# Cross attention as one loop over 64 pairs of heads: keys made turned, values and projections between the score and value products

## The chip, the cores and the metric

One core of a Trainium2 chip (trn2). The number is the device time of one execution in microseconds (us). A pair below is a pair of heads, 128 of the 1024 inner columns.

## The reference, cut to what matters

A decoder layer on x (8 batches of 512 rows of 256) in three stages: self-attention, cross attention, a mixture of experts, each with a residual and a layer norm. The change touches only the cross attention: 16 heads of 64, 1024 context rows, the keys rotated by tables `cos` and `sin`.

```python
lat = layer_norm(latents, ln_lat_g, ln_lat_b)          # (8, 512, 256)
ctx = layer_norm(context, ln_ctx_g, ln_ctx_b)          # (8, 1024, 256)
q = lat @ Wq ; k, v = split(ctx @ Wkv)                 # 16 heads of 64
k = concatenate([k1 * cos - k2 * sin, k2 * cos + k1 * sin])   # halves of 32
attn = softmax(clip(q @ k.T * 0.125, -11.0, 11.0))     # (8, 16, 512, 1024)
x = _layernorm(x + (attn @ v).reshape(8, 512, 1024) @ Wo + bo)
```

## The kernel before

The three stages run one behind the other; `cross_attention` is the second. Each engine has its own program and runs it in order; engines wait for each other by semaphores, counted: `Slots` gives for every use of a PSUM bank the counts at which it is filled and drained. Matrices are split in a high and a low part (`_h`, `_l`), and a product takes three matmuls (`three_terms`).

The stage is a loop over batches (`Fori(0, S)`), and in it two groups `g` of four pairs. In a group:

- *Key and value tiles.* For each of eight tiles of 128 context rows TensorE multiplies keys and values of the four pairs (L872, twelve products of 512 columns, rows on the partitions). VectorE rotates the keys (L1112, L1119, L1124), ScalarE writes their high part (L1014), GpSimd their low part (L800), and TensorE turns both (`k_turn`, L909, eight turns of 128x128), so that columns lie on the partitions; ScalarE copies them to `KT` (L1032) and the values to `V` (L1010). The query of the first pair (L848) stands among the tiles.
- *Pairs.* A pair has four steps `j` of two units `a`, a unit being 128 keys of both heads. TensorE issues the scores of the next step (L836), then the values of this one (L950). Between them, for each unit: ScalarE takes the exponential (L1058), GpSimd clips it (L813), VectorE adds it up (L1203, L1206). Five places hold probabilities. At step 0 stand the sums of the pair before (L856, a product with ones, so that each head's sum lies on 64 partitions) and the next query. VectorE inverts the sums in four pieces (L1179), scales the output (L1186), splits it with ScalarE (L994, L1190).
- *End of the group.* Sums, the next first tile, the projection of the four pairs (L964), added to the residual (L1251). In the second group context rows of the next batch are normalised on VectorE (L1100) and turned (L881); latent rows are turned at the start of the batch (L898). The output is normalised on VectorE and stored by SP (L779).

Of the kernel before, what the change touches and what calls it, by code (L numbers as in the profile page):

```python
# [20 lines left out]
P = 128  # L21
# [7 lines left out]
EPS = 1e-5  # L29
# [550 lines left out]
def cross_attention(nc, x1_dram, context, cos, sin, lg, lb, cg, cb, bo, x2_dram, ident, identr, raw, loaded):  # L580
# [6 lines left out]
    HG, PG = H // 2, PAIRS // 2  # L587
    LO, HI = math.exp(-CLIP), math.exp(CLIP)
    with ExitStack() as ctx:
# [12 lines left out]
        cos_sb = sb("b_cos", [P, CT, HD // 2])  # L602
        sin_sb = sb("b_sin", [P, CT, 2, HD // 2])
# [4 lines left out]
        mhalf = sb("b_mhalf", [P, CT + NT])  # L608
        rows = sb("b_rows", [P, CT + NT, D])
# [3 lines left out]
        KT = [sb(f"b_KT_{n}", [P, PG, CTX], F32R) for n in "hl"]  # L613
# [3 lines left out]
        knat_at = nc.sbuf_base  # L617
        sb("b_knat_front", [P, 2 * B])
        fifth = sb("b_fifth", [P, 2 * B])
# [3 lines left out]
        probs = raw[:, 0:2, :].rearrange("p a n -> p (a n)").rearrange("p (s n) -> p s n", s=4)  # L623

        def unit(p, j, a):

            return (p * 4 + j) * 2 + a

        def place(u):

            n = (u + 2) % 5
            return probs[:, n, :] if n < 4 else fifth[:, :]

        krot = probs[:, 0, :].rearrange("p (a n) -> p a n", a=2)
        kswap = probs[:, 1, 0:HG * HD]

        knat = nc.alloc_sbuf_tensor_at("b_knat", [P, 2, 2 * B], F32R, offset=knat_at)[:, :, :]
        acc = sb("b_acc", [P, 2, 2, B])
        r = sb("b_r", [P, B])
        o = sb("b_o", [P, B])  # L640
        zc = sb("b_zc", [P, 512])
        zl = [probs[:, 3, 0:B], probs[:, 3, B:2 * B]]
        st = sb("b_st", [P, CT + NT, 6])
        mv = sb("b_mv", [P, CT + NT, 2])
        ve = sb("b_ve", [P, CT + NT])
        rs = sb("b_rs", [P, CT + NT])
        ps = ctx.enter_context(nc.psum_tensor("b_ps", [P, 8, 512], F32))

        Q0_AT = 5

        def cx_step(p):

            return 3 if p + 1 < PG else 1

        banks = {"A": 0, "B": 2, 4: 4, 5: 5, 6: 6, 7: 7}
        order = []
        for g in range(2):
            for t in range(CT):
                order.append((("kv", g, t), "BA"[t % 2] if t <= Q0_AT else "AB"[t % 2]))
                if g == 0 and t < KD:  # L660
                    order.append((("lx", t), 6 + t))
                if t == Q0_AT:
                    order.append((("q", g, 0), "B"))
                if t >= 2:
                    order += [(("kt", g, t - 2, a), 4 + 2 * (t % 2) + a) for a in range(2)]
            order += [(("s", g, 0, 0, a), "AB"[a]) for a in range(2)]
            order += [(("kt", g, CT - 2, a), 4 + a) for a in range(2)]
            for p in range(PG):
                for j in range(4):
                    if (p, j) != (PG - 1, 3):  # L670
                        pn, jn = (p, j + 1) if j < 3 else (p + 1, 0)
                        order += [(("s", g, pn, jn, a), "AB"[a]) for a in range(2)]
                    if (p, j) == (0, 0):
                        order += [(("kt", g, CT - 1, a), 6 + a) for a in range(2)]
                    if j == 0:
                        if p:
                            order.append((("sum", g, p - 1), 6))
                        if p + 1 < PG:
                            order.append((("q", g, p + 1), 7 if p else 5))
                        order.append((("o", g, p), 4 + p % 2))  # L680
                    if g == 1 and j == cx_step(p):
                        order.append((("cx", p), 7))
            order += [(("sum", g, PG - 1), 6), (("y", g, 0), 7), (("y", g, 1), 4)]
        slots = Slots(order, {"A": 2, "B": 2}, ("o", "cx"))
# [3 lines left out]
        consts_in = sem("b_consts_in")  # L688
        ctx_in = sem("b_ctx_in")
        lat_in = sem("b_lat_in")  # L690
        x1_in = sem("b_x1_in")
        cx_turned = sem("b_cx_turned")
        q_ready = sem("b_q_ready")
        var_ready = sem("b_var_ready")
        rstd_ready = sem("b_rstd_ready")
        normed = sem("b_normed")
# [3 lines left out]
        zl_ready = sem("b_zl_ready")  # L700
        rotated = sem("b_rotated")
        kh_ready = sem("b_kh_ready")
        knat_ready = sem("b_knat_ready")
        qh_ready = sem("b_qh_ready")
# [7 lines left out]
        stats_taken = sem("b_stats_taken")  # L712
        stored = sem("b_stored")

        def wait_filled(eng, key, b):
            eng.wait_ge(filled[slots.slot(key)], slots.filled(key, b))

        def wait_free(eng, key, b):
            eng.wait_ge(drained[slots.slot(key)], slots.free(key, b))

        def wait_drained(eng, key, b):
            eng.wait_ge(drained[slots.slot(key)], slots.drained(key, b))
# [11 lines left out]
        def drain(key, ins, n=1):  # L734
            ins.then_inc(drained[slots.slot(key)], n)

        def step(g, p, j):
            return (g * PG + p) * 4 + j
# [5 lines left out]
        ZB = 2 * KD  # L744
        ZN = ZB + KD
        ROWS = CT + NT
        NCONST = 4
        with nc.Block() as block:

            @block.sync  # L750
            def _(sp):
                sp.dma_start(rows[:, 0:CT, :], context[0].rearrange("(t p) d -> p t d", p=P)).then_inc(ctx_in, 16)
                sp.dma_start(rows[:, CT:ROWS, :], x1_dram[0].rearrange("(t p) d -> p t d", p=P)).then_inc(lat_in, 16)
                for half in (0, 1):
                    sp.dma_start(sin_sb[:, :, half, :], sin.rearrange("(t p) n -> p t n", p=P)).then_inc(consts_in, 16)
                sp.dma_start(cos_sb[:, :, :], cos.rearrange("(t p) n -> p t n", p=P)).then_inc(consts_in, 16)
# [5 lines left out]
                sp.dma_start(bo_sb[:, :], bo.partition_broadcast(P)).then_inc(consts_in, 16)  # L762

                def load(what, b):
                    dst, src, done = {"context": (rows[:, 0:CT, :], context, ctx_in),
                                      "latents": (rows[:, CT:ROWS, :], x1_dram, lat_in),
                                      "residual": (x1[:, :, :], x1_dram, x1_in)}[what]
                    sp.dma_start(dst, src[bass.ds(b, 1)].rearrange("a (t p) d -> p (a t) d", p=P)).then_inc(done, 16)

                with sp.Fori(0, S) as b:  # L770

                    sp.wait_ge(z_ready, ZB + b * ZN)
                    load("context", (b + 1) % S)
                    sp.wait_ge(stored, b * 16)
                    load("residual", b)
                    sp.wait_ge(z_ready, ZB + b * ZN + KD)
                    load("latents", (b + 1) % S)
                    sp.wait_ge(out_ready, (b + 1) * NT)
                    sp.dma_start(x2_dram[bass.ds(b, 1)].rearrange("a (t p) d -> p (a t) d", p=P), x1[:, :, :]  # L779
                                 ).then_inc(stored, 16)  # L780
# [40 lines left out]
            def scores(pe, b, g, p, j):  # L821
                n = g * PG + p
                for a in range(2):
# [3 lines left out]
                    if j == 0 and a == 0:  # L827
                        pe.wait_ge(q_ready, b * (2 * PG) + n + 1)
# [1235 lines left out]
```

## Time and profile before

| | us |
|---|---|
| median of 3 runs (3082.78 to 3089.83) | 3085.69 |
| the profiled execution | 3065.52 |
| its span, first to last instruction | 3063.8 |
| PE busy in the span (92%) | 2815.1 |
| DVE busy in the span (72%) | 2197.7 |
| POOL busy in the span (52%) | 1597.7 |
| ACT busy in the span (46%) | 1399.8 |

PE is TensorE (PEld its weight loads), DVE VectorE, ACT ScalarE, POOL GpSimd, SP the engine that issues most DMAs (SPq its queue). Times of the rows count from the start of the span. The cross attention takes the stretch from about 636 to 2481 us, which is eight batches of some 228 us. A matmul's duration runs from its start to its modelled end and overlaps with the next, so distances between starts tell what TensorE issues in a time.

### The profile page before, as it was taken

Reading aid. Unit: us, or ns where it says so; the run is one execution under the profiler, and the core shown is the slowest. Engines: PE = TensorE matmul, PEld = TensorE weight load, DVE = VectorE, ACT = ScalarE, POOL = GpSimd, SP = SyncE. Lnnn points to the kernel's source line nnn. Section 1 sums busy time; section 2 is a strip of 40 time slices with the busy share of each in tenths; the row PEclk is TensorE's granted clock in tenths of the full one; section 3 lists DMA queues with packets and bytes.
Section 4 is the critical chain, followed back from the end, with each engine's and each line's share of the span. In section 5 each row is a group of like instructions: output and inputs, shape, how many; then the busy total and the mean of one; then the engine's idle time right before and its main releaser. Section 6 shows DMA issues by size and latency. Waiting matters only on the chain. (4 is left out here: it accounts for less than half of the span.)

```text
span 3063.8 us, 53816 instructions
## 1 busy us (share of the span) xinstructions
PE 2815.1 (92%) x18280; PEld 1988.2 (65%) x18280; DVE 2197.7 (72%) x3383; ACT 1399.8 (46%) x2015; POOL 1597.7 (52%) x1053
## 2 busy tenths in 40 slices
PE   8999999969999999999999999999999969899996
PEld 6888888854654654554554554555455449899996
DVE  4555555558688688778778778778778774488886
ACT  3222222245544554554554554554554532366665
POOL 3222222217547547546546646645645616477885
PEclk9999999989999999999999999999999989999998
DMA  9000000020010010010010010010010024388886
GB/s 268 16 16 15 16 15 16 15 62 1 1 36 1 1 36 1 1 36 1 1 36 1 1 36 1 1 36 1 1 36 1 1 83 156 125 221 224 230 236 183
DMA packets 135358, 165.76 MB, mean 54 GB/s; under 512 B 14992, under 2 KB 105360, under 8 KB 135056
## 3 DMA queue, kind: packets, MB, share of 16 engines
q1 hardware_dynamic: 110752, 132.72, 13.5%
q0 software_dynamic: 14304, 18.75, 3.5%
q10 hardware_dynamic: 10000, 10.38, 1.4%
q8 instruction: 174, 2.85, 0.4%
q14 instruction: 128, 1.05, 0.1%
HBM read 115.92 MB, written 45.90 MB: 53 GB/s over the span
## 5 line engine op out<-in xcount | busy, mean ns | idle before, releaser
L813 POOL TENSOR_SCALAR raw<-raw 128x1024 f32<-128x1024 f32 x416 | 683.2, 1642 | 157.2 <-ACT raw L1058 131.8
L1058 ACT ACTIVATE raw<-b_ps 128x1024 f32<-128x1024 f32 x416 | 410.7, 1021 | 331.6 <-PE b_ps L836 323.6
L950 PE MATMUL b_ps<-raw 128*64 128x512 f32 x1664 | 427.7, 615 | 51.9 <-POOL raw L813 51.2
L1206 DVE TENSOR_TENSOR b_acc<-b_acc,raw 128x1024 f32<-128x1024 f32 x304 | 419.6, 1380 | 68.7 <-POOL raw L813 56.8
L800 POOL TENSOR_TENSOR b_knat<-raw,b_knat 128x512 fp32r<-128x512 f32 x128 | 165.2, 1291 | 426.2 <-ACT b_knat L1014 426.2
L1666 PE MATMUL c_ps<-c_xT_l,c_w_h 128*128 128x256 f32 x1504 | 307.6, 288 | 0.5 <-DVEq L1908 0.5
L950 PEld LDWEIGHTS b_ps<-raw 128*64 128x64 f32 x1664 | 95.4, 135 | 276.7 <-POOL raw L813 162.8
L836 PE MATMUL b_ps<-b_QH,b_KT_h 64*128 64x512 f32 x1024 | 235.5, 456 | 24.1 <-ACT raw L1058 24.1
L836 PEld LDWEIGHTS b_ps<-b_QH,b_KT_h 64*128 64x128 f32 x1024 | 96.9, 185 | 238.9 <-issue 185.9
L1179 DVE RECIPROCAL b_r<-b_ps 128x128 f32<-128x128 f32 x256 | 238.5, 942 | 16.7 <-PE b_ps L856 16.7
L1666 PEld LDWEIGHTS c_ps<-c_xT_l,c_w_h 128*128 128x128 f32 x1504 | 245.6, 194 | 1.8 <-DVEq L1908 0.7
L273 POOL TENSOR_TENSOR a_Pe<-a_Sc,a_same 128x2048 f32<-128x2048 f32 x32 | 117.7, 3679 | 231.1 <-DVE a_Sc L518 157.8
L836 PE MATMUL b_ps<-b_QL,b_KT_h 64*128 64x512 f32 x1024 | 203.6, 393 | 0.0
L1545 POOL TENSOR_TENSOR c_w_l<-c_raw,c_w_h 128x1024 fp32r<-128x1024 f32 x82 | 167.5, 2062 | 68.3 <-ACT c_w_h L1717 68.3
L836 PE MATMUL b_ps<-b_QH,b_KT_l 64*128 64x512 f32 x1024 | 203.1, 392 | 0.0
L502 DVE TENSOR_REDUCE a_Sc<-a_ps 128x32 f32<-128x512 f32 x128 | 80.9, 684 | 149.6 <-PE a_ps L331 149.6
L813 POOL TENSOR_SCALAR b_fifth<-b_fifth 128x1024 f32<-128x1024 f32 x96 | 146.2, 1522 | 71.5 <-ACT b_fifth L1058 66.4
L1666 PE MATMUL c_ps<-c_xT_l,c_w_l 128*128 128x256 f32 x624 | 177.3, 284 | 0.0
L1112 DVE TENSOR_TENSOR raw<-b_ps,b_cos 128x512 f32<-128x512 f32 x129 | 88.8, 689 | 111.1 <-PE b_ps L872 111.1
L1740 ACT ACTIVATE c_hT_h<-c_hid 128x512 fp32r<-128x512 f32 x110 | 69.5, 632 | 190.1 <-DVE c_hid L1906 190.0
L1567 POOL DMA_INDIRECT c_ys<-c_yr,c_goal_u x78 | 130.5, 1673 | 48.6 <-DMA c_ys<-c_yr,c_goal_u 29.5
L1010 ACT ACTIVATE raw<-b_ps 128x512 f32<-128x512 f32 x129 | 77.2, 598 | 162.4 <-PE b_ps L872 162.1
(265 smaller groups left out, 7358.8 us busy)
## 6 DMA issues: line engine op xcount, KB each, us to landing
c_raw<-in_L_ffn_W_dram SPq DMA_DIRECT2D x117, 512.0 KB, 5.8
xs<-zeros ACTq DMA_DIRECT2D x1, 10140.0 KB, 54.6
c_xg<-xs SPq DMA_DIRECT2D x39, 260.0 KB, 6.7
b_rows<-in_ctx_dram SPq DMA_DIRECT2D x9, 1024.0 KB, 6.0
a_xt<-in_x_dram SPq DMA_DIRECT2D x72, 64.0 KB, 2.2
b_rows<-x SPq DMA_DIRECT2D x9, 512.0 KB, 5.3
x<-a_x1t SPq DMA_DIRECT2D x64, 64.0 KB, 1.9
b_x<-x SPq DMA_DIRECT2D x8, 512.0 KB, 5.0
```

What stands on the lines that cost most here:

```text
L273: pool.tensor_tensor(Pe[:, :, :].rearrange("p h (t b) -> p (h t) b", b=BI), Sc[:, t % 2].rearrange("p h t -> p (h t)").unsqueeze(2).broadc ...
L800: pool.tensor_tensor(nat[:, 1, :], krot[:, t % 2, :], nat[:, 0, :].bitcast(F32), ALU.subtract).then_inc(knat_ready, 1)
L813: pool.tensor_scalar(pr, pr, HI, LO, ALU.min, ALU.max).then_inc(clipped, 1)
L836: mm = pe.matmul(bank(key, hh), keys[own, p, t * P:(t + 1) * P], query[own, n % 2, :], start=(i == 0), stop=(i == len(terms) - 1))
L950: mm = pe.matmul(bank(key)[hh * HD:(hh + 1) * HD, :], V[:, t, (2 * p + hh) * HD:(2 * p + hh + 1) * HD], place(unit(p, j, a))[:, hh * B:(hh ...
L1058: ins = act.activation(place(unit(p, j, a)), both(key), ACT.Exp, scale=SCALE)
L1112: dve.tensor_tensor(krot[:, t % 2, :].rearrange("p (h n) -> p h n", n=HD // 2), bank(key).rearrange("p (h n) -> p h n", n=HD // 2), cos_sb ...
L1179: ins = dve.reciprocal(r[:, a * P:(a + 1) * P], bank(key)[:, a * P:(a + 1) * P])
L1206: dve.tensor_tensor(total, total, pr, ALU.add).then_inc(acc_ready, 1)
L1545: pool.tensor_tensor(WS[m][n % 2][1][:, cols], raw[:, n % 2, m, cols], WS[m][n % 2][0][:, cols].bitcast(F32), ALU.subtract).then_inc(w_rea ...
L1567: pool.indirect_dma_start(out=ys[:, :], out_offset=bass.IndirectOffsetOnAxis(ap=goal_u[:, j % 4, t:t + 1], axis=0), in_=yr[:, j % 2, t, :] ...
L1666: mm = pe.matmul(ps[:, 2 * s + m, (hb % 2) * T:(hb % 2 + 1) * T], lhsT, rhs, start=(a == 0), stop=(a == 3 * KD - 1))
```

## The change

All eight batches are written out as one sequence of 64 pairs (`ALL`), without a loop on the chip; n counts pairs, m is the pair within its batch, p within its group.

- *Keys.* They are made one pair ahead, with the columns of one pair on the partitions (weights as the stationary side, 512 context rows as the moving side): two jobs `("k", n + 1, half)`. No key is turned. For the rotation VectorE multiplies from PSUM by `cosT` into `turned` and by `sinT` into `swap_from` (`k_parts`); SP issues four DMAs that exchange blocks of 32 partitions, from `swap_from` to `swap_to` (`swap`); VectorE adds the two (`k_turned`); ScalarE writes the high part (`k_hi`), GpSimd the low part (`k_lo`). `KT` holds two pairs instead of four. The tables are loaded in four copies each and turned at the start.
- *Jobs.* `lump(n, j)` lists what TensorE does at steps 0 and 2 between scores and values: key halves, the next query, value tiles (four at step 2 of the last pair of a group, four at step 0 of the first pair of the next), the group's projection (at step 0 of the second pair of the next group), turned rows of the next batch (in pair 6). The jobs and the sums share two PSUM banks in turn. ScalarE reads values, queries and turned rows at the end of the odd step behind them.
- *Sums.* VectorE turns the sums in blocks of 32x32 (`sum_turned`), inverts sixteen columns and spreads them back with a second block transpose (`inverse`).
- *Norms.* Normalising rows and outputs moves from VectorE to ScalarE (`norm_rows`, `norm_out`), with a small VectorE instruction for the shift; statistics and GpSimd's powers are spread over pairs 0 to 3; the residual's bias is added in four pieces in pair 4. Store, row loads and the residual's load stand among the swaps on SP.
- Removed outside: the copy of the identity that the key turns used.

```diff
-                with pe.Fori(0, S) as b:
...
-                    def k_turn(g, t):
-                                                  knat[:, t % 2, at * P:(at + 1) * P], identr[:, :])
-                            ins = dve.reciprocal(r[:, a * P:(a + 1) * P], bank(key)[:, a * P:(a + 1) * P])
...
+        def lump(n, j):
+            b, m = divmod(n, PAIRS)
+            g, p = divmod(n, PG)
+            key = [("k", n + 1, j // 2)] if n + 1 < ALL else []
+            if j == 0:
+                query = [("q", n + 1)] if n + 1 < ALL else []
+                if p == 0:
+                    jobs = [("v", g, 4), ("v", g, 5)] + key + [("v", g, 6), ("v", g, 7)] + query
+                elif p == 1 and g:
+                    jobs = key + [("y", g - 1, 0), ("y", g - 1, 1)] + query
+                else:
+                    jobs = key + query
+                if m == PAIRS - 2 and b + 1 < S:
+                    jobs += [("cx", b + 1, 0), ("cx", b + 1, 1), ("lx", b + 1, 0), ("lx", b + 1, 1)]
+                return jobs
+            if p == PG - 1 and n + 1 < ALL:
+                return [("v", g + 1, 0), ("v", g + 1, 1)] + key + [("v", g + 1, 2), ("v", g + 1, 3)]
+            if m == PAIRS - 2 and b + 1 < S:
+                return key + [("cx", b + 1, 2), ("cx", b + 1, 3)]
+            return key
...
+                    for key in lump(n, j):
+                        order.append((key, 6 + side % 2))
+                        side += 1
+                if j == 0:
+                    order.append((("o", n), 4 + n % 2))
+                    if n:
+                        order.append((("sum", n - 1), 6 + side % 2))
+                        side += 1
+        order += [(("sum", ALL - 1), 6), (("y", GROUPS - 1, 0), 7), (("y", GROUPS - 1, 1), 5)]
...
+                def swap(n, half):
+                    wait_drained(sp, ("k", n, half))
+                    for q in range(4):
+                        src = q + 1 - 2 * (q % 2)
+                        sp.dma_start(swap_to[32 * q:32 * q + 32, :], swap_from[32 * src:32 * src + 32, :]
+                                     ).then_inc(swapped, 16)
...
+                for n in range(ALL):
+                    b, m = divmod(n, PAIRS)
+                    for half in range(2):
+                        if n + 1 < ALL:
+                            swap(n + 1, half)
+                        if (m, half) == (7, 0) and b + 2 < S:
+                            load_rows(b + 2)
+                        if (m, half) == (3, 0) and b:
+                            store(b - 1)
+                        if (m, half) == (3, 1) and b:
+                            load_residual(b)
...
+                def k_lo(n, half):
+                    m = 2 * n + half
+                    pool.wait_ge(kh_ready, m + 1)
+                    cols = slice(half * HALF, (half + 1) * HALF)
+                    pool.tensor_tensor(KT[1][:, n % 2, cols], turned[:, :], KT[0][:, n % 2, cols].bitcast(F32), ALU.subtract
+                                       ).then_inc(k_ready, 1)
...
+                for n in range(ALL):
+                    b, m = divmod(n, PAIRS)
+                    for j in range(4):
+                        for a in range(2):
+                            u = unit(n, j, a)
+                            wait_drained(pool, ("s", n, j, a))
+                            pool.tensor_scalar(place(u), place(u), HI, LO, ALU.min, ALU.max).then_inc(clipped, 1)
+                            if (j, a) == (0, 1) and n:
+                                k_lo(n, 1)
+                            if (j, a) == (2, 1) and n + 1 < ALL:
+                                k_lo(n + 1, 0)
+                            if m == 2 and (j, a) == (0, 1) and b:
+                                root(2 * b, ROWS, ROWS + NT)
+                            if m == 3 and (j, a) == (1, 1) and b + 1 < S:
+                                root(2 * b + 1, 0, ROWS)
+                            if m == 4 and j in (1, 3):
+                                bias(b, j - 1 + a)
...
+                    if (j, a) == (0, 0):
+                        pe.wait_ge(q_ready, n + 1)
+                        pe.wait_ge(k_ready, 2 * n + 1)
+                    if (j, a) == (2, 0):
+                        pe.wait_ge(k_ready, 2 * n + 2)
...
+                for n in range(ALL):
+                    for j in range(4):
+                        if j < 3:
+                            scores(pe, n, j + 1)
+                        elif n + 1 < ALL:
+                            scores(pe, n + 1, 0)
+                        if j % 2 == 0:
+                            for key in lump(n, j):
+                                job(pe, key)
+                        values(pe, n, j)
+                        if j == 0 and n:
+                            sums(pe, n - 1)
...
+                for n in range(ALL):
+                    b, m = divmod(n, PAIRS)
+                    for j in range(4):
+                        for a in range(2):
+                            exps(n, j, a)
+                            if m == 2 and b and j >= 2:
+                                norm_out(b - 1, 2 * (j - 2) + a)
+                            if b + 1 < S:
+                                if m == 4:
+                                    norm_rows(b + 1, 2 * j + a)
+                                if m == 5 and a == 0:
+                                    norm_rows(b + 1, 8 + j)
+                            if (j, a) == (3, 0) and n:
+                                o_hi(n - 1)
+                        if j == 0 and n:
+                            k_hi(n, 1)
+                        if j == 2 and n + 1 < ALL:
+                            k_hi(n + 1, 0)
+                        if j % 2:
+                            for key in lump(n, j - 1):
+                                read(key)
...
+                def k_parts(n, half):
+                    key = ("k", n, half)
+                    cols = slice(half * HALF, (half + 1) * HALF)
+                    wait_filled(dve, key)
+                    if 2 * n + half:
+                        dve.wait_ge(k_ready, 2 * n + half)
+                    dve.tensor_tensor(turned[:, :], bank(key), cosT[:, cols], ALU.mult)
+                    drain(key, dve.tensor_tensor(swap_from[:, :], bank(key), sinT[:, cols], ALU.mult))
+                def k_turned(n, half):
+                    dve.wait_ge(swapped, 64 * (2 * n + half + 1))
+                    wait_drained(dve, ("k", n, half))
+                    dve.tensor_tensor(turned[:, :], turned[:, :], swap_to[:, :], ALU.add).then_inc(rotated, 1)
...
+                def sum_turned(n):
+                    key = ("sum", n)
+                    wait_filled(dve, key)
+                    if n:
+                        wait_drained(dve, ("o", n - 1))
+                    drain(key, dve.transpose(r[:, :], bank(key)))
+                    wait_drained(dve, key)
+                    link(dve.reciprocal(rc[:, :], r[:, :].rearrange("p (n c) -> p n c", c=32)[:, :, 0]))
+                def inverse(n):
+                    link(dve.transpose(r[:, :].rearrange("p (n c) -> p n c", c=32),
+                                       rc[:, :].unsqueeze(2).broadcast_to([P, B // 32, 32])))
...
+                            at = (j, a)
+                            added(n, j, a)
+                            if at == (0, 0) and n:
+                                k_turned(n, 1)
+                            if at == (0, 1):
+                                if more:
+                                    k_parts(n + 1, 0)
+                                if p == 1 and g:
+                                    projected(g - 1, 0)
+                                    projected(g - 1, 1)
+                            if at == (1, 0) and more:
+                                q_lo(n + 1)
+                            if at == (1, 1) and n:
+                                sum_turned(n - 1)
+                            if at == (2, 0):
+                                if n:
+                                    inverse(n - 1)
+                                if more:
+                                    k_turned(n + 1, 0)
+                            if at == (2, 1) and n:
+                                o_scaled(n - 1)
+                            if at == (3, 0) and more:
+                                k_parts(n + 1, 1)
+                            if at == (3, 1) and n:
+                                o_lo(n - 1)
```

## Rows read from the trace of the kernel before

**Rows 1.** Busy time by stage: stretch, length, PE, PEld, DVE, ACT, POOL (instructions), granted clock, DMA

```profile
1566.00:1793.80 227.80, 210.32 (x1170) 121.15 (x1168) 181.38 (x225) 114.69 (x157) 131.58 (x83) 0.99 0.04 13
...
1595.50:1668.30 72.80, 66.26 (x368) 29.21 (x367) 62.04 (x63) 37.29 (x45) 57.14 (x35) 1.00 0.00 1
1668.30:1679.50 11.20, 11.17 (x64) 8.91 (x65) 8.14 (x12) 2.50 (x4) 0.87 (x1) 0.85 0.01 1
```

**Rows 2.** Timeline of PE, second pair of a group: start, duration, line, tiles, count

```profile
1618.46 1.08 PE L856 MATMUL b_ps<-b_acc,b_ones 128*64 128x512 f32 x4 [0.47 <-DVE b_acc L1206]
1619.47 0.50 PE L848 MATMUL b_ps<-b_lT_h,b_wq_h 128*128 128x512 f32 x1
...
1621.07 1.94 PE L950 MATMUL b_ps<-raw 128*64 128x512 f32 x8
1622.93 0.51 PE L836 MATMUL b_ps<-b_QH,b_KT_h 64*128 64x512 f32 x2
...
1624.51 1.94 PE L950 MATMUL b_ps<-raw 128*64 128x512 f32 x8
1626.38 0.51 PE L836 MATMUL b_ps<-b_QH,b_KT_h 64*128 64x512 f32 x2
```

**Rows 3.** Timeline of PE: a tile and its turns, a projection, the jump back

```profile
1588.44 0.47 PE L872 MATMUL b_ps<-b_wk_h,b_cT_h 128*128 128x512 f32 x1
...
1591.29 0.80 PE L909 MATMUL b_ps<-identr,b_knat 128*128 128x128 f32 x8
1591.92 0.47 PE L872 MATMUL b_ps<-b_wk_h,b_cT_h 128*128 128x512 f32 x1
...
1673.82 0.28 PE L964 MATMUL b_ps<-b_wo_h,b_OT_h 128*128 128x256 f32 x1
...
1679.52 0.39 PE L872 MATMUL b_ps<-b_wk_h,b_cT_h 128*128 128x512 f32 x1
...
1793.79 0.65 PE L898 MATMUL b_ps<-ident,b_rows 128*128 128x128 f32 x4 [1.61 <-issue]
```

**Rows 4.** Timeline of PE at the end of a group

```profile
1668.33 1.97 PE L856 MATMUL b_ps<-b_acc,b_ones 128*64 128x512 f32 x4 [2.63 <-DVE b_acc L1206]
1670.23 0.79 PE L872 MATMUL b_ps<-b_wk_h,b_cT_h 128*128 128x512 f32 x1
```

**Rows 5.** Timelines of DVE and POOL: additions and clips beside each other and alone

```profile
1606.40 1.88 DVE L1206 TENSOR_TENSOR b_acc<-b_acc,b_fifth 128x1024 f32<-128x1024 f32 x1
...
2453.35 1.23 DVE L1206 TENSOR_TENSOR b_acc<-b_acc,raw 128x1024 f32<-128x1024 f32 x1
...
1604.19 1.04 POOL L813 TENSOR_SCALAR b_fifth<-b_fifth 128x1024 f32<-128x1024 f32 x1
1605.31 1.90 POOL L813 TENSOR_SCALAR raw<-raw 128x1024 f32<-128x1024 f32 x1
```

**Rows 6.** Groups by line: line, engine, tiles, count, busy us, mean ns, idle before

```profile
L1179 DVE RECIPROCAL b_r<-b_ps 128x128 f32<-128x128 f32 x199 | 185.2, 942 | 13.8 <-PE b_ps L856 13.8
...
L1112 DVE TENSOR_TENSOR raw<-b_ps,b_cos 128x512 f32<-128x512 f32 x97 | 66.8, 689 | 82.1 <-PE b_ps L872 82.1
...
L1058 ACT ACTIVATE b_fifth<-b_ps 128x1024 f32<-128x1024 f32 x72 | 73.5, 1021 | 39.9 <-PE b_ps L836 39.9
L1014 ACT ACTIVATE b_knat<-raw 128x512 fp32r<-128x512 f32 x97 | 61.5, 634 | 92.4 <-DVE raw L1124 92.4
...
L800 POOL TENSOR_TENSOR b_knat<-raw,b_knat 128x512 fp32r<-128x512 f32 x96 | 123.9, 1291 | 309.6 <-ACT b_knat L1014 309.6
```

**Rows 7.** DMA issues of the page: count, KB each, median us from issue to landing

```profile
a_xt<-in_x_dram SPq DMA_DIRECT2D x72, 64.0 KB, 2.2
```

**Rows 8.** Timeline of SP: eight loads of 64 KB, a table load, the last store

```profile
108.49 3.88 SPq L208 DMA_DIRECT2D a_xt<-in_x_dram  x8
...
640.97 2.70 SPq L756 DMA_DIRECT2D b_cos<-in_L_xattn_cos_dram  x1
...
2477.53 0.40 SPq L779 DMA_DIRECT2D x<-b_x  x1
```

More of the change, by code:

```diff
@@ L851, in sums, with values @@
-            def sums(pe, b, g, p):
-                key = ("sum", g, p)
-                wait_free(pe, key, b)
-                pe.wait_ge(acc_ready, b * (16 * PG) + (step(g, p, 3) + 1) * 2)
+            def values(pe, n, j):
+                key = ("o", n)
+                p = n % PG
+                if j == 0:
+                    wait_free(pe, key)
+                for a in range(2):
+                    t, u = 2 * j + a, unit(n, j, a)
+                    if n % PG == 0:
+                        wait_drained(pe, ("v", n // PG, t))
+                    pe.wait_ge(clipped, u + 1)
+                    for hh in range(2):
+                        mm = pe.matmul(bank(key)[hh * HD:(hh + 1) * HD, :], V[:, t, (2 * p + hh) * HD:(2 * p + hh + 1) * HD],
+                                       place(u)[:, hh * B:(hh + 1) * B], start=(t == 0), stop=(t == CT - 1))
+                    mm.then_inc(pv_done, 1)
@@ L876, in context_turn, with product @@
-            def context_turn(pe, c, dst, before):
-                k, t0 = block_rows(c)
-                pe.wait_ge(normed, before + t0 + 4)
-                for a in range(4):
-                    mm = pe.transpose(dst[:, a * P:(a + 1) * P], rows[:, t0 + a, k * P:(k + 1) * P], ident[:, :])
-                mm.then_inc(cx_turned, 1)
+            def product(pe, key, terms, dst):
+                for a, (lhsT, rhs) in enumerate(terms):
+                    mm = pe.matmul(dst, lhsT, rhs, start=(a == 0), stop=(a == len(terms) - 1))
+                return mm
@@ new lines, in _ @@
+                for n in range(4):
+                    key = ("tab", n)
+                    if n == 0:
+                        pe.wait_ge(table_in, 16 * 8)
+                    for t in range(4):
+                        mm = pe.transpose(bank(key)[:, t * P:(t + 1) * P],
+                                          table[:, n // 2, 4 * (n % 2) + t, :, :].rearrange("p r n -> p (r n)"), ident[:, :])
+                    fill(key, mm)
+                for key in first[4:]:
+                    if key[0] in ("k", "v", "q"):
+                        pe.wait_ge(weights.lo_done, {"k": 1, "v": 2, "q": 3}[key[0]])
+                    job(pe, key)
@@ L980, in _ @@
+                sums(pe, ALL - 1)
+                for a in range(2):
+                    job(pe, ("y", GROUPS - 1, a))
             @block.scalar
@@ new lines, in k_hi, with read @@
+                def k_hi(n, half):
+                    act.wait_ge(rotated, 2 * n + half + 1)
+                    act.activation(KT[0][:, n % 2, half * HALF:(half + 1) * HALF], turned[:, :], ACT.Copy
+                                   ).then_inc(kh_ready, 1)
+                def read(key):
+                    if key[0] == "v":
+                        v_read(key)
+                    elif key[0] == "q":
+                        q_hi(key)
+                    elif key[0] in ("cx", "lx"):
+                        z_split(key)
@@ L1269, in experts @@
+                sum_turned(ALL - 1)
+                inverse(ALL - 1)
+                o_scaled(ALL - 1)
+                o_lo(ALL - 1)
+                for a in range(2):
+                    projected(GROUPS - 1, a)
+                out_sums(GROUPS - 1)
+                variances(ROWS, ROWS + NT)
+                shifted(2 * S - 1, ROWS, ROWS + NT)
 def experts(nc, x2_dram, Wr, rb, W1, W2, W3, Ws1, Ws2, Ws3, out, ident, xs, xs_clear):
```

783 lines of the change are left out of this document (307 added, 476 removed).

## The prediction

> **What bounds the kernel now.** I read the busy time by stage first, for one of the eight batches [rows 1]. A batch takes 227.8 us; in it TensorE is busy for 210.3, VectorE for 181.4, GpSimd for 131.6, ScalarE for 114.7. In the loop over four pairs (1595.5 to 1668.3) TensorE is busy for 66.3 of 72.8 us. So TensorE bounds the attention, and 17.5 us of a batch are its idle time. The change can gain there only by what TensorE no longer issues and by what it no longer waits for.
>
> Then I read what TensorE issues as distances from start to start, because the durations in its timeline overlap. In a pair [rows 2]: two units of scores 1.58 us (1622.93 to 1624.51), two units of values 1.87, so a step of 3.45 and four steps 13.8; sums 1.01; a query 1.60. Twelve products of a key and value tile take 2.85 and the eight turns of its keys 0.63; a projection of four pairs takes 5.70 (1673.82 to 1679.52); the jump back of the loop 1.61 [rows 3].
>
> **TensorE's own work after.** Removed: sixteen groups of turns (10.1 us a batch) and the jump back (1.61). The counts of all other products stay. A pair with its query and both key halves is 13.8 + 1.01 + 1.60 + 2.85 = 19.3; a group of four adds eight value jobs (11.4) and a projection (5.7): 94.2; a batch is 188.4, and six blocks of turned rows add about 3. A query of six products takes 1.60 where six of a tile take 1.43, so I add 0.17 for each of sixteen key jobs that stand alone: 194 us. If TensorE never waited, eight batches would give back 270 us. The question is what it waits for.
>
> **VectorE by sum.** Four reciprocals of 0.94 go [rows 6]. Two block transposes come, which no row shows: not less than one pass over 128x512 from PSUM, 0.69 [rows 6], not more than the 3.8 they replace; I take 0.69, the row of the same shape, and about 0.2 for the small reciprocal. A pair then has seven additions of 1.23 when alone [rows 5] and eleven passes of 0.69: some 16.5 us, under TensorE's 24. By sum it does not bind.
>
> **VectorE and GpSimd together.** A clip takes 1.04 alone and 1.90 beside an addition, an addition 1.23 alone and 1.88 beside a clip [rows 5]: one of the two stands still. In the new order an addition and the next clip are released by the same clip, so the first of two additions usually loses about 0.8. The Trainium skill ("SBUF — State Buffer", Who interferes with whom) states this as an exclusive lock between GpSimd and a VectorE instruction with two SBUF inputs; the trace agrees. By that rule only the order counts, and without it the chains below would each be about 0.8 shorter.
>
> **The new chain of the keys.** Each half of a pair's keys now goes PSUM, `k_parts` (two passes), four DMAs, `k_turned`, `k_hi`, `k_lo`, scores. A DMA of 64 KB lands 2.2 us after its issue [rows 7] and SP issues eight in 3.88 [rows 8]: four swaps land after 3 x 0.49 + 2.2 = 3.7 us. `k_hi` is 0.63, `k_lo` 1.29 [rows 6]. Each of these steps stands in an engine's queue in front of attention work: `k_turned` in front of the next addition, `k_hi` in front of the next exponential, `k_lo` in front of the next clip. Between `k_parts` of the second half (step 3) and `k_turned` (step 0 of the next pair) VectorE has only one addition and one split, so there it waits about 1.5.
>
> I laid out the four kinds of pair with these durations (p = 0 to 3). From the start of scores step 2 to the end of `k_turned` for the next pair: first score unit 1.06, exponential 1.02 [rows 6], clip 1.04, addition 1.23, transpose 0.69 and `k_turned` 0.69, 0.4 for the hand-overs: 6.1, or 6.7 with one lost lock. Where the second half's swap is late (p = 2 and 3, whose first jobs are short), clip 1,0 stands behind `k_lo`, additions 1,0 and 1,1 and `sum_turned` pile up behind it, and it is 8.3. From `k_turned`: `k_hi`, exponential 3,0, `o_hi` (which waits for addition 2,1 and `o_scaled`) and exponential 3,1: 3.4 more. TensorE comes to the scores that need it after 1.58 + 1.87 + 1.58 + 1.6 + 1.87 + 0.8 = 9.3. It waits 6.7 + 3.4 - 9.3 = 0.8 in p = 0 and 1, and 2.4 in p = 2.
>
> p = 3: its step 2 has the jobs v, v, k, v, v on two banks. The key job needs the first value's bank, which ScalarE empties only after exponential 3,1 and a read: 8.3 + 4.05, against 1.58 + 1.87 + 1.58 + 2.85 = 7.9 for TensorE: 4.5 waited. p = 1: the second projection needs the bank of the key job, which `k_parts` empties behind the swap: 1.5 more. A group waits 0.8 + 2.3 + 2.4 + 4.5 = 10, a batch 20.
>
> Pair 6 has six jobs on two banks: the first turned rows wait for `k_parts`, the second for `q_lo`, the last block of step 2 for `k_parts` behind addition 3,0; laid out in the same way that is some 9 us beyond p = 2. Sum: 194 + 20 + 9 = 223, and I take 225 for the row statistics and the powers that now stand between additions and clips (an estimate).
>
> **What is moved.** The norms of rows and outputs (16 passes of 256 columns a batch) go from VectorE to ScalarE, which idles half of a batch [rows 1]: nothing on the path, since they stand behind exponentials of pairs 2, 4 and 5 where TensorE is busy with its jobs; without that cover each delays an exponential by no more than the 0.63 of a pass of 512 columns [rows 6]. On SP the row loads (pair 7) and the store and residual (pair 3) stand between swaps; the residual waits for the store to land, and the next swap is due half a pair later: nothing. Value reads and query splits stand behind an odd step's exponentials on ScalarE; that is where p = 3 loses, above. `q_lo` makes VectorE wait for the whole of a job list, which delays additions but no score, since three of five probability places are free by then: nothing.
>
> **Start and end.** The tables come in eight loads instead of three; the third of before took SP 2.70 from 640.97 [rows 8], so the eighth is issued by about 657 and lands near 662. Sixteen turns, six row blocks with ScalarE's two passes each, the first keys with two swaps and four value jobs follow: first scores near 686. The last batch prepares nothing (27 less); behind the last values stand sums, transposes, both halves of a projection and the norms, about 21. The last store is issued at 686 + 1.6 + 8 x 225.3 - 27 + 21 = 2484, against 2477.5 [rows 8].
>
> **The clock.** After an idle of 2.63 us the sums took 1.97 (1.08 otherwise) and the tile behind them 3.59 (1670.23 to 1673.82) instead of 2.85 [rows 2 to 4]; the granted clock of that stretch was 0.85 [rows 1], so part of it ran at 1.2 GHz instead of 2.4. That is 1.6 lost. The Trainium skill ("TensorE: Matmul & The Clock Gate", Part 1) has the engine fall to its lower level when it idles; the trace agrees. I count the loss at half of the sixteen waits of p = 3: 13 us. So 2497, 20 later.
>
> **Forecast.** The profiled execution is 3065.5; 3065.5 + 20 = 3085. The runs' median, 3085.7, lies 20 above that execution, so I forecast 3106: within 0.2% (6 us) a measurement of this kernel tells nothing, and this is 0.7% slower.
>
> **Rivals.** *Faster.* VectorE is never behind the swap: 6.7 in all pairs. Then the waits are 0.8, 0.8 to 2.3, 0.8, 2.9, some 12 a batch, pair 6 costs 7, the clock holds: 214 a batch, last store 2394, 84 earlier: 3002. For it: VectorE's sum of 16.5 against 24. Against it: the wait of 1.5 behind `k_parts` follows from the queue order alone. It decides at swaps under some 2 us, or if long job lists let the chain run ahead. Chance 0.38.
>
> *Slower still.* The clock falls in all of the p = 3 waits and in pair 6 (23 x 1.6 = 37), or the block transposes take 1.4 each and lengthen the chain twice per pair in p = 2 and 3 (45). For it: every such wait is longer than the 2.63 of the row. Both: 3106 + 24 + 45 = 3175. Chance 0.14.
>
> *No change.* Waits of 11 a group would equal what the removed turns save; with a little less clock loss the time stays within 0.2%: 3086. Chance 0.08. My forecast has 0.40.
>
> **Range.** From 2995, more than half of the faster case, to 3180, the slow one: 0.8. For the forecast alone 3092 to 3135. Faster 0.38, same 0.08, slower 0.54.
>
> **What would show it.** In the profile after: no key turns and no jump; TensorE busy near 194 us a batch; VectorE idle 1 to 2 us for the swap once a pair; TensorE's key job of p = 3 waiting 4 to 5 us for ScalarE's value read; in p = 2 scores waiting 2 us for an exponential; block transposes of 0.7. I am wrong on the fast side if those waits are under 1 us, on the slow side if the clock is low in many stretches or the transposes are long.

## The result and the profile after

The changed kernel takes 3119.78 us, the median of four runs (3110.06 to 3126.39), against 3084.24 for the kernel before: ratio 1.0126, 95% interval 1.0100 to 1.0152. The forecast was 3106 and slower. Its profiled execution took 3118.23 us, 52.7 more than that of before, which lay some 19 below its own median. All of that is cross attention: the first scores start at 681.25 (forecast 686), the last store is issued at 2529.89 (forecast 2497; before 2477.53 [rows 8]), 52.4 later.

One batch, from the first turned rows of pair 6 to the next: stretch, length, then busy time of TensorE, its weight loads, VectorE, ScalarE and GpSimd with the number of instructions, granted clock, DMA.

```profile
1081.11:1312.45 231.34, 204.85 (x1032) 112.66 (x1032) 155.15 (x199) 104.65 (x140) 119.24 (x87) 0.95 0.11 30
```

Against the first of [rows 1] TensorE issues 138 matmuls fewer, is busy 5.5 us less, but idle 26.5 instead of 17.5, and its granted clock is 0.95 instead of 0.99. What it waited for in that stretch (line <- releaser: total, times, longest):

```profile
PE b_ps L960 <- DVE b_swap_from L1142: 8.4, 2, 5.5
PE b_ps L913 <- ACT raw L1002: 5.8, 2, 3.4
PE b_ps L907 <- DVE b_swap_from L1142: 4.1, 2, 2.7
PE b_ps L913 <- DVE b_swap_from L1142: 3.0, 2, 1.7
PE b_ps L960 <- DVEq L1154: 1.9, 1, 1.9
PE b_ps L883 <- POOL b_KT_l L838: 1.7, 2, 0.8
PE b_ps L898 <- POOL raw L856: 1.4, 2, 1.0
```

Nearly all are waits for one of the two side banks. L960 (turned rows, pair 6) and L907 (sums, pairs 2 and 3) wait until VectorE has emptied the key job's bank, L960 once (1.9, DVEq is VectorE's sequencer) the query's; L913 waits in pairs 3 and 7 until ScalarE has read a value tile, in pairs 1 and 5 (the second projection) for VectorE. Scores (L883) wait for new keys only 0.8 at a time. The wait of pair 3 on TensorE, then ScalarE:

```profile
1235.99 0.40 PE L913 MATMUL b_ps<-b_wv_h,b_cT_l 128*128 128x512 f32 x1
1239.79 0.50 PE L913 MATMUL b_ps<-b_cT_h,b_wk_h 128*128 128x512 f32 x1 [3.40 <-ACT raw L1002]
1240.12 0.46 PE L913 MATMUL b_ps<-b_cT_l,b_wk_h 128*128 128x512 f32 x1
1240.38 0.63 PE L913 MATMUL b_ps<-b_cT_h,b_wk_l 128*128 128x512 f32 x1
1240.81 0.63 PE L913 MATMUL b_ps<-b_cT_h,b_wk_h 128*128 128x512 f32 x1
...
1243.77 0.39 PE L913 MATMUL b_ps<-b_wv_l,b_cT_h 128*128 128x512 f32 x1
1244.00 0.39 PE L913 MATMUL b_ps<-b_wv_h,b_cT_l 128*128 128x512 f32 x1
```

```profile
1235.97 0.63 ACT L1025 ACTIVATE b_KT_h<-b_turned 128x512 fp32r<-128x512 f32 x1 [4.76 <-DVE b_turned L1147]
1236.51 1.01 ACT L1046 ACTIVATE raw<-b_ps 128x1024 f32<-128x1024 f32 x1
1237.71 0.63 ACT L1038 ACTIVATE b_OT_h<-b_o 128x512 fp32r<-128x512 f32 x1 [0.19 <-DVE b_o L1172]
1238.25 1.00 ACT L1046 ACTIVATE b_fifth<-b_ps 128x1024 f32<-128x1024 f32 x1
1239.15 1.07 ACT L1002 ACTIVATE raw<-b_ps 128x512 f32<-128x512 f32 x2
```

ScalarE stands 4.76 us until VectorE has made `k_turned` (L1147), then takes `k_hi`, an exponential, `o_hi` and an exponential before it reads the tile. After the wait matmuls start 0.43 us apart (1240.38 to 1240.81) until about 1243.8, then 0.23 to 0.24: the same work nearly twice as long, as at 1.2 GHz against 2.4. Pair 6's last wait, here that of the next batch, is followed by the same:

```profile
1327.72 0.60 PE L960 MATMUL b_ps<-ident,b_rows 128*128 128x128 f32 x4
1333.86 1.12 PE L960 MATMUL b_ps<-ident,b_rows 128*128 128x128 f32 x4 [5.54 <-DVE b_swap_from L1142]
1334.90 3.68 PE L898 MATMUL b_ps<-raw 128*64 128x512 f32 x8
1338.51 0.79 PE L883 MATMUL b_ps<-b_QH,b_KT_h 64*128 64x512 f32 x2
```

Two units of values take 3.61 there (1334.90 to 1338.51), 1.87 in [rows 2]. The granted clock (the figure before the last two) of the stretches behind four waits, in this order: the sums' 2.74 in pair 2, pair 3's, pair 6's last, and pair 7's 2.44:

```profile
1203.43:1208.20 4.77, 4.77 (x17) 2.14 (x17) 3.59 (x5) 1.02 (x1) 2.80 (x3) 0.50 0.23 57
1239.79:1243.80 4.01, 4.01 (x11) 3.18 (x12) 2.26 (x4) 0.43 (x1) 1.69 (x1) 0.57 0.00 0
1334.90:1338.50 3.60, 3.60 (x9) 0.76 (x8) 2.06 (x5) 1.41 (x2) 0.00 (x0) 0.50 0.30 73
1129.20:1132.60 3.40, 3.40 (x14) 2.49 (x15) 2.50 (x4) 0.73 (x2) 1.71 (x1) 1.00 0.00 0
```

So not every long wait was followed by slow matmuls: behind pair 7's the clock stayed at 1.00 in this batch.

### The profile page after: what moved, and what is told of

Same layout as the page of the kernel before. It is cut to its first block and busy times, and to the rows that moved or that the text cites. A ratio compares the mean times of both kernels' runs of the same rounds, so it can differ in the third digit from the quotient of the medians.

```text
span 3116.5 us, 46384 instructions
## 1 busy us (share of the span) xinstructions
PE 2772.7 (89%) x17196; PEld 1924.7 (62%) x17244; DVE 2009.7 (64%) x3174; ACT 1313.1 (42%) x1869; POOL 1497.4 (48%) x1077
## 5 line engine op out<-in xcount | busy, mean ns | idle before, releaser
L856 POOL TENSOR_SCALAR raw<-raw 128x1024 f32<-128x1024 f32 x410 | 546.6, 1333 | 494.3 <-ACT raw L1046 468.6
L1203 DVE TENSOR_TENSOR b_acc<-b_acc,raw 128x1024 f32<-128x1024 f32 x308 | 432.4, 1404 | 156.8 <-POOL raw L856 146.7
L838 POOL TENSOR_TENSOR b_KT_l<-b_turned,b_KT_h 128x512 fp32r<-128x512 f32 x128 | 204.0, 1593 | 281.0 <-ACT b_KT_h L1025 278.8
L883 PEld LDWEIGHTS b_ps<-b_QH,b_KT_h 64*128 64x128 f32 x1024 | 97.7, 186 | 269.2 <-issue 223.0
L883 PE MATMUL b_ps<-b_QH,b_KT_h 64*128 64x512 f32 x1024 | 236.9, 458 | 26.5 <-POOL b_KT_l L838 18.8
L1025 ACT ACTIVATE b_KT_h<-b_turned 128x512 fp32r<-128x512 f32 x128 | 80.9, 632 | 415.7 <-DVE b_turned L1147 415.7
L883 PE MATMUL b_ps<-b_QL,b_KT_h 64*128 64x512 f32 x1024 | 205.0, 395 | 0.0
L883 PE MATMUL b_ps<-b_QH,b_KT_l 64*128 64x512 f32 x1024 | 203.7, 392 | 0.0
L856 POOL TENSOR_SCALAR b_fifth<-b_fifth 128x1024 f32<-128x1024 f32 x102 | 132.8, 1302 | 123.9 <-ACT b_fifth L1046 117.5
L913 PE MATMUL b_ps<-b_cT_h,b_wk_h 128*128 128x512 f32 x256 | 118.4, 462 | 48.9 <-ACT raw L1002 44.0
L1141 DVE TENSOR_TENSOR b_turned<-b_ps,b_cosT 128x512 f32<-128x512 f32 x128 | 88.0, 688 | 113.1 <-PE b_ps L913 68.8
```

The lines of the kernel that those rows point to most:

```text
L838: pool.tensor_tensor(KT[1][:, n % 2, cols], turned[:, :], KT[0][:, n % 2, cols].bitcast(F32), ALU.subtract).then_inc(k_ready, 1)
L856: pool.tensor_scalar(place(u), place(u), HI, LO, ALU.min, ALU.max).then_inc(clipped, 1)
L883: mm = pe.matmul(bank(key, hh), keys[own, n % 2, t * P:(t + 1) * P], query[own, n % 2, :], start=(i == 0), stop=(i == len(terms) - 1))
L913: mm = pe.matmul(dst, lhsT, rhs, start=(a == 0), stop=(a == len(terms) - 1))
L1141: dve.tensor_tensor(turned[:, :], bank(key), cosT[:, cols], ALU.mult)
L1203: dve.tensor_tensor(total, total, place(u), ALU.add).then_inc(acc_ready, 1)
```

## The experiments

All were timed in rounds with the kernel before on the same chip; a ratio is to that kernel, and the changed one's is the 1.0126 above. "Gain" is the difference of two ratios, in us of 3084. The first question: is the loss made by too few side banks for the lists of jobs, by the exchange of the keys, or by the clock behind the waits?

**rows_apart.** Pair 6's row blocks spread over more steps (ScalarE reads each list a step later, VectorE's `z_lo` calls follow):

```diff
-                if m == PAIRS - 2 and b + 1 < S:
-                    jobs += [("cx", b + 1, 0), ("cx", b + 1, 1), ("lx", b + 1, 0), ("lx", b + 1, 1)]
...
-                return key + [("cx", b + 1, 2), ("cx", b + 1, 3)]
+                if m == PAIRS - 1 and next_b:
+                    return key + [("cx", b + 1, 3)] + query
...
+                return {1: [("lx", b + 1, 0), ("lx", b + 1, 1)], 2: key + [("cx", b + 1, 0)],
+                        3: [("cx", b + 1, 1), ("cx", b + 1, 2)]}[j]
```

> Only the six row blocks of pair 6 are spread: two at step 1, one at step 2, two at step 3, one in pair 7, so that at most two jobs of a list need a bank. Theory (too few banks in pair 6): the waits of 2.9, 1.5 and 5.5 us go, with some 4 us of slow matmuls behind them, seven times: 80 to 100 us less than the changed kernel, so 3020 to 3040, faster than the kernel before. Rival (the chain of the keys sets the pace, the waits only move): less than 30 us gained, 3090 or more.

3049.82, ratio 0.9889 (0.9855 to 0.9923): a gain of 73 us. The waits of 2.9, 1.9 and 5.5 are gone; new ones of 1.3 to 1.6 stand in pairs 6 and 7, and in pair 2 one of 2.5 for an exponential.

**tiles_apart.** Value tiles spread; rows stay (`late` is 1 for the program's first pair, else 0):

```diff
-                    jobs = [("v", g, 4), ("v", g, 5)] + key + [("v", g, 6), ("v", g, 7)] + query
...
-                return [("v", g + 1, 0), ("v", g + 1, 1)] + key + [("v", g + 1, 2), ("v", g + 1, 3)]
+                return {1: [("v", g, 5 - late), ("v", g, 6 - late)], 2: key + [("v", g, 7 - late)],
+                        3: [("v", g, 7)] if late else []}[j]
...
+            if p == PG - 1 and more:
+                return {1: [("v", g + 1, 0), ("v", g + 1, 1)], 2: key + [("v", g + 1, 2)],
+                        3: [("v", g + 1, 3), ("v", g + 1, 4)]}[j]
```

> Only the value tiles are spread over steps 1 to 3, one or two at a step, instead of four about a key job; rows stay as in the changed kernel. Theory (a list of five on two banks makes TensorE wait for ScalarE's read): the waits of 3.4 and 2.4 us in pairs 3 and 7 go, with 1.7 of slow matmuls behind each: 8 x 9.2 = some 70 us less, 3050. Rival (the reads and the chain come later anyway): under 25 us less.

3015.14, ratio 0.9772 (0.9738 to 0.9806): a gain of 109, more than expected. Its batch of 217.19 has 15.9 of idle time instead of 26.5: besides the 5.8 of the value reads, the 3.0 of the second projections are gone too (no run shows why).

```profile
1060.49:1277.68 217.19, 201.29 (x1032) 111.30 (x1032) 152.81 (x199) 105.34 (x140) 117.30 (x87) 0.96 0.12 32
```

**no_exchange.** No `swap`, and `k_turned` adds `swap_from` in place of `swap_to`, so the keys are not the rotated ones.

> The exchange of 32-partition blocks by DMA is left out: the keys' second product is added without being moved, with no wait for a transfer. Theory (banks): TensorE's long waits stay, only the share that stood behind the late exchange goes: 25 to 60 us less, 3060 to 3095. Rival of the prediction (the exchange is the cause, below some 2 us all waits shrink): 100 us less or more, 3020 or below.

3098.59, ratio 1.0065 (1.0044 to 1.0087): a gain of 19, under both. The wait for ScalarE's read is what it was, 5.8 in two of a batch, longest 3.4.

```profile
PE b_ps L958 <- DVE b_swap_from L1140: 7.8, 2, 5.5
PE b_ps L911 <- ACT raw L1000: 5.8, 2, 3.4
```

In pair 3 ScalarE stands as long for `k_turned` as with the exchange (4.76) and reads the tile as long after it (3.17 us from `k_hi`; 3.18 with it):

```profile
1230.75 0.63 ACT L1023 ACTIVATE b_KT_h<-b_turned 128x512 fp32r<-128x512 f32 x1 [4.76 <-DVE b_turned L1144]
1233.92 1.07 ACT L1000 ACTIVATE raw<-b_ps 128x512 f32<-128x512 f32 x2
```

VectorE comes to `k_turned` there without idle time before it in both runs (1235.25 and 1230.02): its place in VectorE's queue counts, not the transfer.

**filled.** Products that are thrown away, where TensorE would idle:

```diff
+                again = 0
+                if key[0] == "cx" and key[1] and key[2] == 2:
+                    again = 16
+                if key[0] == "v" and key[1] and key[2] == 1:
+                    again = 12
+                for _ in range(again):
+                    pe.matmul(bank(key), wk[0][:, 0:P], wk[1][:, 0:512], start=True, stop=True)
```

> Work is added and thrown away: in the changed kernel 16 more products of 512 columns ahead of the third context block of pair 6 (into its own bank, overwritten), 12 ahead of the second value tile of a group. The waits end when they ended before, but TensorE is busy in most of each. Theory (idling lowers the granted clock, and that costs 1.7 to 2.5 us behind each long wait): 30 to 40 us less in spite of more work, about 3085. Rival (the slow matmuls behind a wait have another cause, or the waits are set by TensorE's own order): no change or slower, 3115 to 3140.

3098.81, ratio 1.0055 (1.0041 to 1.0069): 22 us faster with more work; of the expected size two thirds. A batch holds 40 matmuls more, its granted clock is 0.98, and it is 3.0 us shorter:

```profile
1078.66:1307.00 228.34, 210.04 (x1072) 117.95 (x1072) 155.08 (x199) 104.77 (x140) 120.20 (x87) 0.98 0.11 31
```

Forty products at 0.235 are 9.4 us; TensorE is busy only 5.2 longer, so the others took 4.2 less. That much of the batch was the clock behind the filled waits. Behind pair 6's last wait, now 1.91 long, two units of values take 1.87 (3.61 above), at a granted clock of 1.00:

```profile
1328.73:1330.60 1.87, 1.87 (x9) 0.48 (x8) 1.70 (x3) 1.41 (x2) 0.00 (x0) 1.00 0.32 78
```

**both_apart.** The two edits together.

> Row blocks and value tiles both spread. Theory (each list of jobs waits for its own banks, so the two gains are independent): the gains of the two runs add, some 67 and 104 us, so 2945. Rival (both waits stand before one slow chain of the keys, which then sets the pace): not more than half of the smaller gain on top of the larger, 2980 or more.

2949.83, ratio 0.9557 (0.9509 to 0.9606): a gain of 175, where the two alone gave 73 and 109. They add within their intervals, as independent waits would; the rival's slow chain behind both did not show.

**both_no_exchange.** The same without the exchange.

> Rows and value tiles spread, one buffer, and the exchange left out: the second product of the keys is added without being moved and without a transfer. Against the run with both spread (2950). Theory (the lists, not the exchange, hold TensorE; with the lists apart the exchange stands behind few waits): about the 20 us that it was worth in the changed kernel, 2930. Rival (with the lists gone the chain of the keys is the next pace): 60 us or more, 2890 or below.

2928.24, ratio 0.9510 (0.9474 to 0.9546): some 14 us, its interval overlapping that of the run with the exchange. With the lists apart too, the exchange is hidden all but little.

**reciprocals.** `sum_turned` with four `dve.reciprocal` of 128 columns, `inverse` empty.

> The changed kernel with the sums inverted as before, four reciprocals of 0.94 us and no block transpose; 3.8 us of VectorE in place of 1.7 in every pair, all of it ahead of the second key pass. Prediction's step (VectorE does not bind by its sum): within 15 us of the changed kernel. Rival (VectorE's queue ahead of the keys is the path): 64 x 1 to 2 us more, 3180 to 3240.

3138.74, ratio 1.0181 (1.0133 to 1.0229): some 17 us over the changed kernel, just over my bound of 15 and far from the rival; the intervals overlap. VectorE was busy 11.8 us longer in a batch (166.98 against 155.15) and the batch 3.3 longer.

**both_two.** `turned` gets two halves, and `k_parts` waits for `k_lo` of two halves before.

> As the run with both lists spread, and the rotated keys have two buffers, so that VectorE's first key pass no longer waits for GpSimd's low part of the half before. Theory (the sums of pairs 2 and 3 wait for a bank that this pass empties late): some 1 us off each wait of TensorE for the key passes, 3 a batch: 25 us less than with both spread, 2920. Rival (the pass is late for other reasons, its place behind additions): within 8 us of it.

2938.69, ratio 0.9526 (0.9480 to 0.9572): 10 us, less than the theory's 25, and the intervals overlap. The sums' wait in pair 2 fell from 2.75 to 1.41, but 9 us later TensorE waited 2.88 for an exponential. ScalarE stood there until VectorE had made the shift, with that exponential queued behind it:

```profile
1157.78 0.60 ACT L1060 ACTIVATE b_x<-b_x,b_shift,b_rs 128x256 f32<-128x256 f32 x1 [4.44 <-DVE b_shift L1132]
1158.28 1.00 ACT L1050 ACTIVATE b_fifth<-b_ps 128x1024 f32<-128x1024 f32 x1
```

**norms_later.** `norm_out` only at step 3 of pair 2, two at a time.

> As both spread with two buffers, but ScalarE normalises the outputs behind the exponentials of step 3 of pair 2, two at a time, instead of one behind each of steps 2 and 3. Theory (ScalarE waits for VectorE's shift with the next exponential queued behind it, and TensorE then 2.9 us for that exponential): 3 to 4 us of wait and slow matmuls go in each of seven batches, 20 to 28 us less than the run with two buffers, 2912 to 2918. Rival (two passes behind each other then delay step 3's exponentials as much): within 8 us.

2931.59, ratio 0.9512 (0.9476 to 0.9549): 4 us, the rival's size. The exponential's wait went, and in its place scores waited 2.33 for `k_lo`:

```profile
1159.52 0.51 PE L888 MATMUL b_ps<-b_QH,b_KT_h 64*128 64x512 f32 x2 [2.33 <-POOL b_KT_l L843]
```

**best.** Meant to remove the waits left in both_two: sums a step later (`sum_turned` at (2, 0), `inverse` at (2, 1), `o_scaled` at (3, 0)), projections at steps 1 and 2.

> As the run with both lists spread and two buffers, and the sums a step later (so that the bank they take is long empty), the two halves of a projection at steps 1 and 2. Theory (banks of the sums and of the second projection are the waits that are left): 3 to 5 us a batch less, 2880 to 2900. Rival (outputs are scaled later, the exponentials wait for them): no gain over the run before, 2920 or more.

3046.60, ratio 0.9881 (0.9834 to 0.9928): 109 us slower than both_two, past even the rival. The next jobs now take the bank of the sums, which VectorE empties too late:

```profile
PE b_ps L918 <- DVE b_r L1172: 12.5, 4, 5.7
PE b_ps L965 <- DVE b_r L1172: 3.5, 1, 3.5
```

**y_apart.** Only the second half of that edit, on both_two:

```diff
-                    return key + [("y", g - 1, 0), ("y", g - 1, 1)] + query
+            if p == 1 and g:
+                return {1: [("y", g - 1, 0)], 2: key + [("y", g - 1, 1)], 3: []}[j]
```

with `projected` at (2, 0) and (3, 0), `out_sums` at (3, 1), and `o_hi` of that pair after its last exponential.

> As both spread with two buffers, and the halves of a projection stand at steps 1 and 2 of pair 1 instead of both at step 0; sums stay at step 0. Theory (the second half waits 0.5 to 0.9 us for the key job's bank, and the long list makes additions wait): 5 to 15 us less than 2939. Rival (the halves push other jobs back by as much, or ScalarE's split of outputs then waits for the second half): no gain.

2887.09, ratio 0.9367 (0.9330 to 0.9403): 49 us faster than both_two, far more than expected. I had counted TensorE's wait for the bank and missed VectorE's for the two halves: in both_two it stood 7.3 us a batch before them (L1192), with additions and the sums queued behind it; in y_apart 0.3 (L1194).

```profile
DVE b_x L1192 <- PE b_ps L918: 7.3, 4, 2.2
```

```profile
DVE b_x L1194 <- PE b_ps L918: 0.3, 1, 0.3
```

It is the fastest kernel of the study, 6.3% under the one before. A batch of both_two, then its own:

```profile
1047.08:1255.46 208.38, 196.51 (x1032) 109.12 (x1033) 153.17 (x198) 105.15 (x141) 123.83 (x87) 0.99 0.13 34
1041.62:1242.22 200.60, 194.51 (x1035) 109.14 (x1033) 153.39 (x199) 105.46 (x141) 123.27 (x86) 1.00 0.13 35
```

Of the 7.8 us between them 5.8 are idle time of TensorE and 2.0 busy time; its longest wait fell from 2.9 (for that exponential) to 1.6. That VectorE's wait was the cause is argued and not shown: the same edit moved `out_sums` and `o_hi`.

## Why the prediction was right, and where its terms were not

The sign and the mechanism held: what the removed turns save is lost in waits that come from the order of the queues and the two side banks. That the time came so near is in part luck: the waits were 4.5 us a batch shorter than forecast, the clock's loss 8.7 longer. By terms of one batch, us (225.3 of the prediction's sum and 1.6 of the clock make 226.9):

| | forecast | measured |
|---|---|---|
| TensorE's own work | 194 | 194.5, busy in y_apart at clock 1.00 |
| waits, all but pair 6's row blocks | 20 + 2 | 16.2 |
| waits of pair 6's row blocks | 9 | 10.3 |
| matmuls slowed by the clock | 1.6 | 10.3 |
| batch | 226.9 | 231.3 |

Waits are read from the table of the first section (8.4 + 1.9 of 26.5 are the row blocks). The clock's is 204.85 - 194.51: the lists of the two kernels hold the same products, and what else differs in busy time (modelled ends before a wait) is small: a granted clock of 0.95 over 231.34 us is 11.6 us of full clock less, a part of it in idle time. Eight times 4.4 is 35 us; less 5 for the earlier start, 2527 follows from the forecast's 2497, and 2529.89 was measured.

*TensorE's own work* held to half a us. *The clock* is the term that was mis-sized: 13 us where some 74 are measured, the difference in TensorE's busy time over the whole stage, in the changed kernel and in y_apart:

```profile
681.00:2530.00 1849.00, 1622.01 (x8192) 891.17 (x8190) 1233.53 (x1547) 820.15 (x1091) 951.97 (x686) 0.95 0.11 29
681.00:2298.00 1617.00, 1547.98 (x8180) 865.79 (x8178) 1215.20 (x1547) 826.88 (x1090) 983.64 (x690) 0.99 0.12 33
```

I charged 1.6 to half of the waits of pairs 3 and 7 alone. Of these fifteen waits twelve were followed by slow matmuls, each costing up to 1.7 (some nine starts 0.43 apart in place of 0.235); pair 6's were in every batch, at a higher cost, and the sums' of 2.4 to 2.8 in pair 2 in three of seven batches. The Trainium skill ("TensorE: Matmul & The Clock Gate", Part 1) has an idle engine fall to its lower level; the trace agrees, and the filled run shows that keeping it busy gives time back. My slow rival had this as one condition, all of these waits at 37 us: it nearly came, at twice that price. Its other condition, block transposes of 1.4, did not.

*The waits* were near in sum, 26.5 against 31, and partly for other reasons. Pair 3: 3.4 (2.4 in pair 7) against 4.5, by the chain of ScalarE that I laid out, though not for the late swap that I gave as its reason. Pair 1: 1.7 and 1.4 for the second projection against 1.5. Scores for new keys 0.8, as forecast. Pair 2: no 2.4 for an exponential in this batch, but 2.7 of the sums for the key job's bank, which I had not seen. Pair 6: 2.9, 1.9 and 5.5, of the forecast size.

*The exchange* I overrated. VectorE does wait for it as forecast, 10.9 us in seven waits of the batch shown. But queues behind it were to lengthen the chain from 6.7 to 8.3 in pairs 2 and 3, so that without it some 8 us a batch, 64 in all, would go; 19 went, and pair 3's wait stayed at 3.4. The faster rival, as I had put it, was therefore wrong in its condition: the lists decide, not the exchange.

*Block transposes* take 0.71 and 0.70, the small reciprocal 0.25: 0.69 and 0.2 were taken.

```profile
L1162 DVE STREAM_TRANSPOSE b_r<-b_ps 128x512 f32<-128x512 f32 x62 | 44.2, 712 | 37.3 <-PE b_ps L907 37.3
L1167 DVE STREAM_TRANSPOSE b_r<-b_rc 128x512 f32<-128x512 f32 x61 | 42.8, 701 | 0.0
L1164 DVE RECIPROCAL b_rc<-b_r 128x16 f32<-128x16 f32 x62 | 15.7, 254 | 2.1
```

That *VectorE does not bind by its sum* held in the changed kernel (reciprocals: 11.8 us more of VectorE a batch, 3.3 longer), though the sum was 19.4 a pair (155.15 over eight) and not 16.5, among other things because additions took 1.40 on average and not the 1.23 of one alone. It says nothing of waits in its queue, as y_apart suggests. *Norms on ScalarE at nothing* holds for the changed kernel but for waits of 1.5 for an exponential in four batches; in both_two they cost 2.9. And the 20 us that I added for the kernel before, whose profiled execution lay under its median, did not belong to the kernel after (3118.23 against 3119.78); by luck they hid 20 of the 33 that the steps missed.

Not settled: how much of the 49 us of y_apart is VectorE's wait and how much the moved `out_sums` and `o_hi`; why one wait of 2.4 is followed by slow matmuls and another is not; and whether the last 6 us of idle time in its batch can go.

## What to carry to other kernels

When work is moved between others so that TensorE never pauses, count the buffers that it fills, and for each the instruction that empties it with everything queued in front of that one: here spreading a list of five jobs on two banks gave 109 us, more than the some 94 of key turns and jumps that the rewrite removed, and with the rows spread as well the kernel was 4% faster than before, 6% with a second key buffer and the projection's halves apart. A long idle time of TensorE can be paid twice, once as the wait and once in the slow matmuls behind it. A wait on a slack engine can still count when the work queued behind it feeds the tight one.

## What the runs showed of the hardware that was not expected

- Throwing 40 products a batch into the waits made the program 22 us faster. In y_apart's batch, with no wait over 1.6, TensorE ran at a granted clock of 1.00; in the changed kernel's, with six waits of 1.9 to 5.5, at 0.95.
- GpSimd's low part of the keys takes 1.59 on average (128 of them), 1.29 in [rows 6], on the same shape: one at 1432.40 took 1.84 while an addition ran from 1431.91 to 1433.12. So an addition that another engine's order brings beside it delays it too, here by 0.55 and on average by 0.30, less than the 0.86 of a clip [rows 5]; I had counted this for clips alone.
- The exchange, four DMAs of 64 KB inside the chip's memory, lands 2.0 us after each issue; taking out all 512 of them gave only 19 us.

```profile
b_swap_to<-b_swap_from SPq DMA_DIRECT2D x512, 64.0 KB, 2.0
```
